# Head pairs in a deeper pipeline and a final norm by pairs of tiles, in a two-layer fused transformer

**Trace summary.** How to read it: one execution, slowest core, us unless ns; L and a number is a source line. 1 busy time by engine, 2 the same in 40 slices (tenths; PEclk the granted TensorE clock), 3 DMA queues, 4 the chain that set the end, 5 groups by cost and what they waited for, 6 DMA issues and landing times.

```text
span 1303.1 us, 23477 instructions
## 1 busy us (share of the span) xinstructions
PE 1093.6 (84%) x7200; PEld 904.7 (69%) x7200; DVE 683.4 (52%) x1607; ACT 403.5 (31%) x824; POOL 343.5 (26%) x256
## 2 busy tenths in 40 slices
PE   5589979896299999999999949979999997756654
PEld 4368867775188888888888845558788886555433
DVE  0375637766544444444444448855665654625546
ACT  0245555652022221222222214433544442313100
POOL 0000001221464162456050037053443332212101
PEclk8789989996599999999999979988989887956877
DMA  6411144320431330330300025301100110334442
GB/s 228 137 41 48 48 141 144 98 89 26 155 132 55 126 126 29 126 126 26 125 30 29 21 69 173 98 22 30 32 24 25 29 32 17 113 97 149 142 129 71
DMA packets 68920, 109.44 MB, mean 84 GB/s; under 512 B 10757, under 2 KB 53861, under 8 KB 66509
## 3 DMA queue, kind: packets, MB, share of 16 engines
q1 hardware_dynamic: 40448, 52.11, 12.9%
q0 software_dynamic: 5904, 34.61, 7.4%
q10 hardware_dynamic: 22493, 21.71, 5.0%
HBM read 76.93 MB, written 32.74 MB: 84 GB/s over the span
## 4 chain that ended last, share of the span: by engine, by line
PE 67%; DVE 14%; issue 6%; DMA 5%; ACT 4%; ACTq 1%; POOL 1%; SPq 1%; DVEq 1%; POOLq 0%; PEld 0%; PEldq 0%
PE psum L1715 18%; PE psum L1730 9%; PE psum L1571 6%; PE psum L1851 5%; PE psum L1828 4%; PE psum L1803 4%; PE psum L1723 3%; PE psum L1635 2%; DMA work<-in_patches 2%; PE psum L1538 2%; PE psum L1841 1%; PE psum L1853 1%; DVE work L1311 1%; PE psum L1552 1%; PE psum L1875 1%
## 5 line engine op out<-in xcount | busy, mean ns | idle before, releaser
L1219 DVE TENSOR_TENSOR work<-work,psum 128x512 f32<-128x512 f32 x86 | 59.3, 689 | 221.3 <-ACT work L726 221.3
L1715 PE MATMUL psum<-w_high,xT_high 128*128 x344 | 139.5, 406 | 1.1 <-DVE xT_low L1213 1.1
L1715 PE MATMUL psum<-w_high,xT_low 128*128 x344 | 135.7, 394 | 0.0
L1715 PE MATMUL psum<-w_low,xT_high 128*128 x344 | 135.7, 394 | 0.0
L726 ACT ACTIVATE work<-psum 128x512 f32<-128x512 f32 x86 | 51.5, 599 | 208.2 <-PE psum L1715 208.2
L1730 PE MATMUL psum<-w_high,hidT_high 128*128 x344 | 103.9, 302 | 0.6 <-DVE hidT_low L1226 0.6
L1730 PE MATMUL psum<-w_low,hidT_high 128*128 x344 | 96.8, 282 | 0.0
L1730 PE MATMUL psum<-w_high,hidT_low 128*128 x344 | 96.8, 281 | 0.0
L516 POOL TENSOR_TENSOR w_low<-big,w_high 128x6144 fp32r<-128x6144 f32 x7 | 94.2, 13462 | 0.6
L1828 PE MATMUL psum<-wexp,work 128*128 128x282 f32 x256 | 86.5, 468 | 4.9 <-POOL wexp L542 4.9
L514 POOL CAST w_high<-big 128x6144 fp32r<-128x6144 f32 x7 | 37.3, 5323 | 190.3 <-PE psum L1730 179.5
(11 more groups left out here) (287 smaller groups left out, 2376.6 us busy)
## 6 DMA issues: line engine op xcount, KB each, us to landing
big<-in_w_gu POOLq DMA_DIRECT2D x7, 2048.0 KB, 8.5
work<-v_scratch SPq DMA_DIRECT2D x32, 256.0 KB
big<-in_w_down POOLq DMA_DIRECT2D x7, 1024.0 KB, 11.2
work<-slot_in_scratch SPq DMA_DIRECT2D x43, 128.0 KB, 2.0
slot_out_scratch<-work ACTq DMA_DIRECT2D x43, 128.0 KB, 1.7
v_scratch<-work SPq DMA_DIRECT2D x18, 256.0 KB, 2.0
work<-in_rope SPq DMA_DIRECT2D x18, 192.0 KB, 2.4
work<-in_patches SPq DMA_DIRECT2D x8, 384.0 KB, 4.4
```

Of the source, the lines that this page charges most:

```text
L1219: nc.vector.tensor_tensor(hid[:, s, :], sil[:, s, :], psum[:, 2 * s + 1, :], ALU.mult).then_inc(S("hid_ready"), 1)
L1715: m = nc.tensor.matmul(psum[:, 2 * half + a, :], f32r(x_[:, s, k, :]), f32r(w_[:, ds(at + k * 2 * F + a * F + half * 512, 512)]), start=(k ...
```

**Old kernel.**

| what | us |
|---|---|
| median of 3 timed runs | 1292.67 (1292.54 to 1309.09) |
| the profiled execution | 1304.97 |
| its span, first to last instruction | 1303.1 |
| head pairs, about | 1208 to 1256 |
| final norm, about | 1256 to 1303 |

**Task.**

```python
hg = jnp.take_along_axis(h[:, None, :, :], idx[..., None], axis=2)
q = jnp.einsum('hbcd,hde->hbce', hg, Wq) + bq[:, None, None, :]
kv = jnp.einsum('hbcd,hde->hbce', hg, Wkv) + bkv[:, None, None, :]
k, v = jnp.split(kv, 2, axis=-1)
att = jnp.einsum('hbid,hbjd->hbij', q, k) * scale
p = jax.nn.softmax(att, axis=1)
av = jnp.einsum('hbij,hbjd->hbid', p, v)
ao = jnp.einsum('hbid,hde->hbie', av, Wo) + bo
outs = jnp.zeros_like(t).at[b_ids, tok].add(ao)
y = t + outs
yn = (y - mu) * jax.lax.rsqrt(var + 1e-05) * ln_g + ln_b
```

**Change tried.** In the pairs, TensorE begins with q, k, v of pairs 0 and 1; a turn is then scores of p, output products of p-1, q, k, v of p+2. DVE's turn is the maximum of p, `add_biases(p+1)`, `add_out_bias(p-1)`, `weigh(p)`. ScalarE's turn is the exponential of p, then the stores of p-1. Scores alternate between banks 2 and 3, v has two places. The loads keep their waits; in SP's list the load of `wf` for pair p+1 stands ahead of that of `wof` for pair p. The loops of this part are written out.

In the final norm the work goes by nine pairs of tiles over a ring of six banks and six output places. DVE: statistics of pair p, scale of pair p-1 (reciprocal of the root, and minus the mean times it), gain of pair p-2. ScalarE: root of pair p (eps as its bias), normalisation of pair p-1 out of the bank. POOL adds `h3b`, SP issues the stores, each on its output place's own semaphore. The selection is read where it lies, so POOL's copies go. Elsewhere a few semaphores are merged under one name.

```diff
             def load_wof(p_):
                 sp.wait_ge(S("aof_ps"), 2 * p_ + 2)
+                sp.dma_start(wof[:, p_ % 2, :], w_of[p_, :, :]).then_inc(S(f"wof_ld{p_ % 2}"), 16)
+            load_wf(0)
+            for p_ in range(PAIRS):
+                if p_ + 1 < PAIRS:
+                    load_wf(p_ + 1)
+                load_wof(p_)
...
+            for t in range(TILES):
+                sp.wait_ge(S("out_ready"), t + 1)
...
+                    sp.dma_start(out.rearrange("s b d -> b s d")[t * GB:(t + 1) * GB, :, :], o1[:, t % GT, :]).then_inc(S(f"out_st{t % GT}"), 16)
...
+            for t in range(TILES):
+                pool.wait_ge(S("o1_ready"), t + 1)
+                nc.gpsimd.tensor_tensor(o1[:, t % GT, :], o1[:, t % GT, :], h3b[:, t, :], ALU.add).then_inc(S("out_ready"), 1)
...
+            for p_ in range(PAIRS):
+                s = p_ % 2
+                act.wait_ge(S("mf_ready"), p_ + 1)
+                act.wait_ge(S("af_ready"), p_ + 1)
+                nc.scalar.activation(ef, psum[:, 2 + s, 0:SEQ], ACT.Exp, bias=mf[:, s:s + 1], scale=DHF ** -0.5, accum_out=rf[:, s:s + 1]).then_inc(S("ef_ready"), 1)
+                if p_:
+                    store_pair(p_ - 1)
+            store_pair(PAIRS - 1)
+            def root5(p_):
+                act.wait_ge(S("ln_stats"), ROOT_5 + p_ + 1)
+                at = 2 * p_ % GT
+                nc.scalar.activation(rg[:, at:at + 2], mvg[:, at:at + 2, 1], ACT.Sqrt, bias=eps[:, :]).then_inc(S("ln_root"), 1)
+            def norm5(p_):
+                act.wait_ge(S("scale_ready"), TILES // 2 + p_ + 1)
+                for t in (2 * p_, 2 * p_ + 1):
+                    if t >= GT:
+                        act.wait_ge(S(f"out_st{t % GT}"), 16 * (t // GT))
+                    nc.scalar.activation(o1[:, t % GT, :], psum[:, t % GT, 0:D], ACT.Identity, bias=mvg[:, t % GT, 0:1], scale=rg[:, t % GT:t % GT + 1]).then_inc(S("y_read"), 1)
+            root5(0)
+            for p_ in range(1, TILES // 2):
+                root5(p_)
+                norm5(p_ - 1)
+            norm5(TILES // 2 - 1)
...
+            add_biases(0)
+            for p_ in range(PAIRS):
+                best_of(p_)
+                if p_ + 1 < PAIRS:
+                    add_biases(p_ + 1)
+                if p_:
+                    add_out_bias(p_ - 1)
+                weigh(p_)
+            add_out_bias(PAIRS - 1)
...
+            def scale5(p_):
+                rows = slice(2 * p_ % GT, 2 * p_ % GT + 2)
+                dve.wait_ge(S("ln_root"), ROOT_5 + p_ + 1)
+                step(nc.vector.reciprocal(rg[:, rows], rg[:, rows]))
+                nc.vector.scalar_tensor_tensor(out=mvg[:, rows, 0], in0=mvg[:, rows, 0], scalar=-1.0, in1=rg[:, rows],
+                                               op0=ALU.mult, op1=ALU.mult).then_inc(S("scale_ready"), 1)
+            def gain5(p_):
+                for t in (2 * p_, 2 * p_ + 1):
+                    dve.wait_ge(S("y_read"), t + 1)
+                    nc.vector.tensor_tensor(o1[:, t % GT, :], o1[:, t % GT, :], rowv[:, 3, :], ALU.mult).then_inc(S("o1_ready"), 1)
+            for p_ in range(TILES // 2 + 2):
+                if p_ < TILES // 2:
+                    stats5(p_)
+                if 1 <= p_ <= TILES // 2:
+                    scale5(p_ - 1)
+                if p_ >= 2:
+                    gain5(p_ - 2)
...
+            qkvf_pair(0)
+            qkvf_pair(1)
+            for p_ in range(PAIRS):
+                pe.wait_ge(S("kf_ready"), p_ + 1)
+                nc.tensor.matmul(psum[:, 2 + p_ % 2, 0:SEQ], blockones, kf, start=True, stop=True).then_inc(S("attf_ps"), 1)
+                if p_:
+                    heads_out(p_ - 1)
+                if p_ + 2 < PAIRS:
+                    qkvf_pair(p_ + 2)
+            heads_out(PAIRS - 1)
+            for t in range(TILES):
+                if t >= GT:
+                    pe.wait_ge(S("y_read"), t - GT + 1)
+                nc.tensor.matmul(psum[:, t % GT, 0:D], ident, xg[:, t, :], start=True, stop=False)
+                if t % HT == 0:
+                    pe.wait_ge(S(f"aofl_ld{t // HT % 2}"), 16 * (t // GT + 2))
+                nc.tensor.matmul(psum[:, t % GT, 0:D], sel_all[:, t, :], aofl[:, t, :], start=False, stop=True).then_inc(S("yf_ps"), 1)
```

More of the change, by code:

```diff
@@ L480, in _ @@
                                  aof_d[ds((g * GT + r * HT) * P, HT * P), :].rearrange("(n p) d -> p n d", p=P)).then_inc(S(f"aofl_ld{r}"), 16)
+            for t in range(TILES):
+                sp.wait_ge(S("out_ready"), t + 1)
+                if t < TILES - 1:
+                    sp.dma_start(out.rearrange("s b d -> b s d")[t * GB:(t + 1) * GB, :, :], o1[:, t % GT, :]).then_inc(S(f"out_st{t % GT}"), 16)
+                else:
+                    sp.dma_start(out.rearrange("s b d -> b s d")[SEQ - LASTB:SEQ, :, :], o1[0:LASTB * IMAGES, t % GT, :]).then_inc(S(f"out_st{t % GT}"), 16)
+            for n in range(GT):
+                sp.wait_ge(S(f"out_st{n}"), 16 * GROUPS)
         @block.gpsimd
         def _(pool):
[L484 to L487, removed]
+            nc.gpsimd.memset(zeros[:, :], 0.0).then_inc(S("pool_did"), 1)
+            nc.gpsimd.memset(ones[:, :], 1.0).then_inc(S("pool_did"), 1)
+            nc.gpsimd.memset(minus16[:, :], -16.0).then_inc(S("pool_did"), 1)
+            nc.gpsimd.memset(eps[:, :], 1e-5).then_inc(S("pool_did"), 1)
             def scatter(t):
@@ L645, in _ @@
             keep_qkT(TILES - 1)
-            act.wait_ge(S("fills"), 4)
+            act.wait_ge(S("pool_did"), FILLS)
             def exp0(b):
@@ L906, in _ @@
                 act.sem_inc(S(f"aof_st{s}"), 32)
[L907 to L936, removed]
+            aof_bh = aof_d.rearrange("(b h) d -> b h d", h=HF)
+            def store_pair(p_):
+                s = p_ % 2
+                act.wait_ge(S("aof_ready"), 2 * p_ + 4)
+                act.dma_start(aof_bh[0:P, 2 * p_:2 * p_ + 2, :], aofm[:, s, :, :]).then_inc(S(f"aof_st{s}"), 16)
+                act.dma_start(aof_bh[P:SEQ, 2 * p_:2 * p_ + 2, :], aofr[0:REST, s, :, :]).then_inc(S(f"aof_st{s}"), 16)
@@ L1462, in bias, with add_biases @@
                 return bf[:, ds(p_, 1), x:x + 1].rearrange("p a b -> p (a b)")
-            def add_biases(p_, s):
+            def add_biases(p_):
+                s = p_ % 2
                 dve.wait_ge(S("qkvf_ps"), p_ + 3)
@@ L1487, in add_out_bias @@
                                             rowv[0:rows, 2, :].unsqueeze(1).to_broadcast([rows, 2, D]), ALU.add).then_inc(S("aof_ready"), 1)
[L1489 to L1501, removed]
@@ new lines, in _, with stats5 @@
+            add_biases(0)
[7 more added lines that the diff above has]
+            add_out_bias(PAIRS - 1)
+            dve.wait_ge(S("af_ready"), PAIRS + 1)
+            dve.wait_ge(S("h3b_ld"), 16 * TILES)
+            def stats5(p_):
+                for t in (2 * p_, 2 * p_ + 1):
+                    dve.wait_ge(S("yf_ps"), t + 1)
+                    m = nc.vector.bn_stats(stg[:, t % GT, :], psum[:, t % GT, 0:D])
+                step(m)
+                for t in (2 * p_, 2 * p_ + 1):
+                    m = nc.vector.bn_aggr(mvg[:, t % GT, :], stg[:, t % GT, :])
+                m.then_inc(S("ln_stats"), 1)
@@ L1987, in qkvf_pair, with heads_out @@
                 m.then_inc(S("qkvf_ps"), 1)
-            def pair_pe(p_, s, i, i_next, last=False):
-                pe.wait_ge(S("kf_ready"), p_ + 1)
-                nc.tensor.matmul(psum[:, 2, 0:SEQ], blockones, kf, start=True, stop=True).then_inc(S("attf_ps"), 1)
-                if not last:
-                    qkvf_pair(p_ + 1, 1 - s, i_next)
-                pe.wait_ge(S(f"wof_ld{s}"), 16 * (i + 1))
+            def heads_out(p_):
+                s = p_ % 2
+                pe.wait_ge(S(f"wof_ld{s}"), 16 * (p_ // 2 + 1))
                 pe.wait_ge(S("af_ready"), p_ + 2)
```

96 lines of the change are left out of this document (29 added, 67 removed).

**Outcome.** New time over old: 0.986, so faster.

| | before | after |
|---|---|---|
| median of 4 runs each | 1300.72 us (1292.54 to 1309.09) | 1273.34 us (1267.79 to 1281.00) |
| ratio, with its 95% interval | | 0.986 (0.9817 to 0.9903) |
| the profiled execution, its span | 1304.97, 1303.1 | 1271.32, 1269.5 |

A forecast was written before the change was run, and what follows sets the result against it. Latency was taken to bound the pair stage, and likewise the norm, by groups of six. Savings of 7.9 + 9.65 = 17.55 us took the profiled 1304.97 to 1287.4; scaled by 0.99, the median becomes 1275, range 1267 to 1287.

The forecast's parts named there:

- the steps of 3.9 to 4.1: Pair stage: scores of successive pairs 3.9 to 4.1 us apart, with q, k, v products waiting for `wf`.
- the turns of 2.4 to 2.6: Final norm: statistics of successive pairs of tiles 2.4 to 2.6 us apart, with DVE's 2.5 us the longest.
- the additions of 0.6: Final norm: each of POOL's additions takes about 0.6 us a tile, 1.2 a pair.
- The circle over `wof` and `wf`: Pair stage: `wf` queues behind `wof`, which waits for output products; 8.0 us over two pairs, 4.0 a pair.
- my floor of 3.5 for TensorE alone: Pair stage: lower bound of 3.5 us a pair, with TensorE itself the limit, if a load landed within 2.6 us.
- The tail: End of the pair stage: 7.4 us behind pair 5 for output products and biases of the last pairs, without cover.
- TensorE never waited for them, so nothing is gained: Final norm: removing POOL's copies of the selection saves nothing.
- (a): Both stages: loads land sooner, 3.5 us a pair, DVE's operations overlap to 2.2, normalisations 0.38; 22.2 saved, 1270.6; chance 0.13.
- (b): Final norm: POOL and DVE exclude each other in every pair, 10.8 us lost; 6.8 saved, 1286; chance 0.12.
- (c): Pair stage saves nothing, its period held by the loads and their traffic; only 9.65 us saved, 1283; chance 0.10.
- (d): Both stages: TensorE is granted the lower clock level; 13.7 us lost, 1306; chance 0.05.
- (e): Final norm: ScalarE reloads tables between root and normalisation, becoming the bound at 4.1 us a pair; no chance of its own.

The follow-up runs named there:

- e5: Changed kernel with the loads of `wf` one pair further ahead of `wof` in SP's list; 1270.82 us in one timed run.
- e2: Changed kernel with the head pairs of before, so only the final norm is new; 1285.66 us, ratio 0.9945 to before.
- e7: Changed kernel with `wf` loaded earlier and the last six tiles' additions on DVE, both together; 1266.02 us, ratio 0.9806 to before.
- e1: Changed kernel with the final norm of before, so only the head pairs are new; 1284.14 us, ratio 0.9941 to before.
- e3: Changed kernel with the additions of the norm's last six tiles moved from GpSimd to DVE; 1273.44 us, ratio 0.9838.
- e4: Kernel before with one small GpSimd copy added near the end of the norm, nothing else; 1298.71 us in its single run.
- e6: Changed kernel without the norm's multiplication by the gain, DVE only signalling in its place; 1272.53 us in one timed run.

**Why the prediction was right, and where it wasn't.**

The direction and the size held, 1275 foretold and 1273.34 measured, and so did the mechanism of the pairs and of the norm's turns. But most terms were too long, one was missing, and that the sum for the norm came out is luck. In the profiled execution the changed part saved 21.3 us, where the sum had 17.55. Of the signs named beforehand, the waits for `wf`, the exponential without a wait for stores and the single table load came; the steps of 3.9 to 4.1 (3.52), the turns of 2.4 to 2.6 (1.96) and the additions of 0.6 (0.81) did not, and one gain at the end did take over 0.9 us (0.94).

**The pair stage: 37.4 foretold, 33.5 measured.** The circle over `wof` and `wf` was the right one: alternate pairs do wait for `wf`, and e5 takes that wait away. But it went round in 7.0 and 7.4 us (the output products of pairs 0, 2 and 4 ended at 1205.16, 1212.13 and 1219.56) instead of 8.0. Three of the sizes were off. (1) The start. I let the products of pair 0 run 3.11 us, as before; after, 48 products took 3.13, at the upper level of the clock. So `wf` of pair 2 was issued 1.7 us after the first product instead of 3.3, landed after 3.1 instead of 3.6, and the output products of pair 0 ended at 8.2 us instead of 10.5: 2.3 of the 3.9. Most of it is no merit of the change: those first products ran at the lower level before, in e2 and in e7, and at the upper one after and in e1, e3, e4, e5 and e6, with the old order of pairs as with the new. In e4, which has the pairs of before:

```profile
1202.65 1.69 PE L1987 MATMUL psum<-wexp 128*64 128x141 f32 x24 [1.87 <-POOL wexp L569]
```

Its pair stage took 43.3 us; against that the change saves 9.8 in the pairs, and not 11.8. (2) The step. From there to the output products of pair 5 it went 3.54 a pair instead of 3.9, 1.8 us over five pairs. The load of `wf` followed that of `wof` by 0.37 us instead of 0.58 (1205.20 and 1205.57; before, two register instructions of SP's loop stood ahead of each such load, and the loops are now written out), and the eight loads landed in 3.4 us in the median instead of 3.6, the fastest in 3.0, where none that I had read came under 3.3:

```profile
DMA to landing us min/median/max: 3.0/3.4/4.6
```

And my floor of 3.5 for TensorE alone was too high: the output products begin before the scores' record ends, and a pair takes 3.25, as the earlier trace rows had it. So the step came out at my lower bound, not at the 4.0 that I took. (3) The tail, 7.4 foretold, took 7.6, some 0.9 of it because its last output products ran at the lower level.

**The norm: 32.5 foretold, 32.7 measured, and right by two errors.** The last store went 25.1 us after the first product, not 29.0 (and the terms listed there add up to 29.2: a slip of 0.2). Of the 4.1 us between, 1.2 come from the sixth tile, whose statistics began at 6.8 instead of 8.0, as the clock rose with the third tile and not with the fourth; 0.5 from the rest of its turn (1.6 instead of 2.2) and 3.1 from the six turns behind it, 1.98 on the mean instead of 2.5; 0.8 were given back behind the last turn. I had summed rows of single instructions; in pairs they overlap: two statistics 0.75 to 0.86 in most turns against 0.84, two aggregations 0.25 instead of 0.31, and two gains 0.75 instead of 0.97. The gain is the term that I bounded from both sides (0.422 and 0.487) and took at the nearer row, the upper; measured alone it is 0.41, the lower. Working the other way, GpSimd's additions take 0.76 us in the turns and 0.84 at the end, where I had 0.61 from the only row nearly as wide, and at the end six of them stood in one piece: the 0.8 us given back. Then the end: I had 3.5 us from the last store's issue, as before, and it was 7.6. The landing took 3.3; the rest is the DRAIN, a term that is missing from the prediction. My step "TensorE never waited for them, so nothing is gained" looked at what waits for GpSimd within the norm and not at when GpSimd ends: moving the last addition of every tile to it made its end the program's end. e3 and e4 show that from both sides.

**Total.** Of the 21.3 us in the profiles some 2 are the clock in the pairs, as e4 shows, and the old norm alone moves by about 1 from one execution to the next (42.2, and 41.0 in e1). Timed, the change saves 1.4% of about 1292, 18 us, with an interval of 12.5 to 23.6: that holds 17.55 and 21.3 alike.

**The rivals.** (a), all covers hold, 22.2 us saved: nearest to the profile, and not by its sum alone. Its step of 3.5 a pair came (3.54), and DVE's operations overlapped further than its 2.2 (1.96); the normalisations took 0.56 and not its 0.38, and the DRAIN, which it lacked too, took 4 us back. (b), GpSimd and DVE exclude each other at 1.2 us a pair: no, though they do meet. In the turn above the product with the mean, L1534, has both inputs in SBUF and ends at 1248.24 + 0.25 = 1248.49, when GpSimd's two additions have ended at 1246.94 + 1.52 = 1248.46; one turn before it is 0.20 and one with nothing beside it 0.16. At the end it took 0.49, and two gains 1.28 instead of 0.75 beside the six additions. The price is up to 0.1 us a turn and some 0.9 of DVE's time at the end, since DVE's statistics from PSUM run beside the additions, as the order let expect. The rule that I cited from the Trainium skill, SBUF — State Buffer, section "Who interferes with whom", agrees with where these operations end. (c) fell: the pairs saved 11.8 us, 9.8 against e4. (d) fell for the stages as a whole, the clock being 0.94 in the pairs and 0.99 from 1240 to 1256; only the last products of the pairs and the first tiles of the norm were at the lower level. (e) ScalarE loaded one table, at 1231.3, before the norm.

**What to carry to other kernels.**

When work is moved between engines at the end of a kernel, look at where each engine's own program ends: an engine whose last operation moves towards the end of the program brings its own end with it, here 7.4 us for GpSimd, of which 4.0 stood bare, and shifting only the last few operations to another engine takes that out again. When a stage becomes dense, a queue that carries two loads with different due times becomes a wait of its own, here 1.1 us; the order of issue on it is worth reading beside the products' order. And a forecast that is right in its sum deserves a look at its terms: here a missing 4 us stood against 4 us of durations that were taken too long.

**What the runs showed of the hardware that was not expected.**

- GpSimd's DRAIN at the end of the program goes on for 7.4 us after its last operation, whether that was a 0.30 us copy or an addition of 0.8. The DRAIN records of the other engines are shorter: DVE's 0.02 to 1.6 us, ScalarE's 0.01 to 0.6.
- The first products after the same idle time of 1.87 us ran at the upper level of the clock in six profiled executions and at the lower in three, which moves the pair stage by some 1.3 to 1.5 us from one execution to the next; before and e4 have the same code there, 24 products in 3.11 and in 1.69 us.
- GpSimd's addition of one 128x256 tile to another took 0.72 to 0.73 us where DVE made no gains (e6), and 0.84 in the median of after, where it did.
